# Setup of a fused transformer-like kernel merged into its first key groups, and the mixer's scale and shift rows held in PSUM

### What does this kernel compute?

```python
mod = (_silu(L0_c) @ L0_wmod).reshape(4, 6, 1, -1)
sa, ca, ga, sb, cb, gb = (mod[:, i] for i in range(6))
ga = (2 * (ga >= 0) - 1) * jnp.maximum(jnp.abs(ga), 0.25)      # gb likewise
h = _layernorm(x) * (1 + ca) + sa
# _L0_attn_ref: q, k, v = h @ W.T + b per head; features exp(q_or_k @ proj.T - diag - stab);
# kv = sum over the keys; out = (q' kv / normaliser) @ Wo.T + bo
x = x + ga * _L0_attn_ref(h, ...)
x = x + gb * _L0_ffn_ref(_layernorm(x) * (1 + cb) + sb, ...)   # experts
mod = (_silu(L1_c) @ L1_wmod).reshape(4, 6, 1, -1)             # second layer's six sections
x = x + ga * _L1_attn_ref(_layernorm(x) * (1 + ca) + sa, ...)  # mixer: long convolution
x = x + gb * _L1_ffn_ref(_layernorm(x) * (1 + cb) + sb, ...)
```

### Which lines change?

The function `modulation` and its barrier go away. Its work and the weight loads are spread over `attention`: some runs before the first group (`*_setup`), some at chosen steps of the order. Loads are issued from two queues (SyncE's and ScalarE's). The columns of shift and scale are turned on TensorE from SBUF where they were read back from DRAM. The gating of Wo moves from VectorE to GpSimd. The setup's buffers lie over buffers that are used later, so each engine waits at one step for the setup's end (`setup_over`). In the mixer's normalisation the scale and shift rows are copied to PSUM by ScalarE, and VectorE reads them there; the product -mean x rstd goes from VectorE to GpSimd.

```diff
-def modulation(c, a, mod_dram, stored):
-...
-        end_stage(c, used)
...
+        def setup_over(engine):
+
+            engine.wait_ge(mods_stored[0], 16)
+            engine.wait_ge(mods_stored[1], 16)
+            engine.wait_ge(out_gated, 1)
+
+        def sp_setup():
+            for l in range(2):
+                sp.dma_start(cs[l][:, :], a[f"L{l}_c"]).then_inc(ld_cond[l], 16)
+            sp.dma_start(*modulation_part(0, 0)).then_inc(ld_wmod[0], 16)
+            sp.dma_start(xt[:, 0], x_t[:, 0:G, :]).then_inc(ld_x[0], 16)
...
+            load_proj(sp, range(0, H, 2))
+            for n in range(1, PARTS):
+                sp.dma_start(*modulation_part(0, n)).then_inc(ld_wmod[n], 16)
+            sp.dma_start(xt[:, 1], x_t[:, G:2 * G, :]).then_inc(ld_x[1], 16)
...
+            sp.wait_ge(mod_step[0], 8)
+            sp.dma_start(mod_drams[0], mod[0][:, :, :]).then_inc(mods_stored[0], 16)
+            sp.wait_ge(mods_stored[0], 16)
+            mod_rows(sp, ga_row[:, :, :], mod_dram, GA, ld_gate)
...
+        def act_setup():
+            for n in range(3):
+                load_weight(act, n)
+            for l in range(2):
+                act.wait_ge(ld_cond[l], 16)
+                act.activation(sg[l][:, :], cs[l][:, :], ACT.Sigmoid).then_inc(sigmoid_done, 1)
+            load_proj(act, range(1, H, 2))
+            for n in range(3, 5):
+                load_weight(act, n)
+            act.wait_ge(ld_biases, 32)
+            act.wait_ge(columns_ready, 1)
...
+        def pe_setup():
...
+            modulation_product(0, 0)
+            for n in range(3):
+                turn_weight(n)
...
+        def pe_late_setup():
+            pe.wait_ge(mod_step[1], 2)
+            pe.wait_ge(ld_proj, 16 * H)
+            for i in range(NPAIR):
+                t = pe.transpose(ps[i // 4 * 4][:, i % 4 * P:i % 4 * P + P], blocks[:, i, :], c.ident[:, :])
+            t.then_inc(proj_turned, 1)
+            pe.wait_ge(columns_ready, 1)
+            for n in range(3, 5):
+                turn_weight(n)
+            for n in range(1, PARTS):
+                modulation_product(0, n)
...
+                if (name, part, i) == ("key", 1, 2):
+                    pool_gates()
+                elif (name, part, i) == ("query_out", 0, 0):
+                    setup_over(pool)
...
+                if (name, part, i) == ("load_again", 0, 0):
+                    sp.wait_ge(mod_step[1], 8)
+                    sp.dma_start(mod_drams[1], mod[1][:, :, :]).then_inc(mods_stored[1], 16)
+                    setup_over(sp)
...
+                if step == ("key", 4, 0):
+                    pe_late_setup()
+                elif step == ("key_exp", 0, 0):
+                    pe.wait_ge(feat_ready, 1)
+                    pe.wait_ge(mod_step[0], 5)
+                elif step == ("key", 0, 2):
+                    pe.wait_ge(weight_copied, 5)
+                    for n in range(PARTS):
+                        modulation_product(1, n)
...
+                if step == ("key", 4, 0):
+                    dve_late_setup()
+                    dve.wait_ge(ld_bv, 16)
+                elif step == ("key", 4, 2):
+                    dve_second_modulation()
+                elif step == ("key_sums", 0, 0):
+                    setup_over(dve)
...
+                if step == ("key_sums", 2, 0):
+                    setup_over(act)
...
@@ mixer @@
+                        pool.tensor_tensor(rs[:, u % 2, 2, :], rs[:, u % 2, 2, :], rs[:, u % 2, 1, :], ALU.mult).then_inc(shifts, 1)
...
+                    if g % BG == 0:
+                        b = g // BG
+                        act.wait_ge(ld_scale[b], 32)
+                        act.activation(ps[ROWS + b][:, 0:D], ca_row[:, b, :], ACT.Copy)
+                        act.activation(ps[ROWS + b][:, D:2 * D], sa_row[:, b, :], ACT.Copy).then_inc(rows_kept, 1)
...
-                    m = dve.tensor_tensor(view(h3[:, :, :], [1, G], [NT, D], at=g * G), at[:, g % NA],
-                                          view(sa_row[:, g // BG, :], [0, G], [1, D]), ALU.add)
+                    m = dve.tensor_tensor(view(h3[:, :, :], [1, G], [NT, D], at=g * G), at[:, g % NA], bank_row(g // BG, 1), ALU.add)
...
+                        dve.tensor_scalar(rs[:, u % 2, 2, :], mv[:, u % 2, :, 0], -1.0, None, ALU.mult)
...
-                        chain(scale(dve, 2 * u - 2))
-                        shift(2 * u - 2)
-                    if u < NU:
-                        dve.wait_ge(rstd, u + 1)
-                        dve.scalar_tensor_tensor(out=rs[:, u % 2, 2, :], in0=mv[:, u % 2, :, 0], scalar=-1.0, in1=rs[:, u % 2, 1, :],
-                                                 op0=ALU.mult, op1=ALU.mult).then_inc(shifts, 1)
-                    if u:
+                        chain(dve.tensor_tensor(xn, xn, bank_row(g // BG, 0), ALU.mult))
+                        shift(g)
```

More of the change, by code:

```diff
@@ L304, in attention_order, with attention @@
     return order
-def attention(c, a, x, hrow, logits_dram, logit_tops, mod_dram, acc):
+def attention(c, a, x, hrow, logits_dram, logit_tops, mod_drams, mods_stored, acc):
     nc = c.nc
@@ L310, in attention @@
     ps = c.ps
+    mod_dram = mod_drams[0]
     x_t = x.rearrange("b (n p) d -> p (b n) d", p=P)
@@ L336, in attention @@
         igb_row = sb("inverse_gate_rows", [P, 2, D])
[L337 to L344, removed]
@@ L429, in attention @@
+        columns = sb("shift_scale_columns", [P, 2, KH, B])
+        sa_col, ca_col = columns[:, 0], columns[:, 1]
         xt = sb("x_tiles", [P, 2, G, D])
-        xr = sb("x_again", [P, 2, G, D])
-        h2 = sb("expert_in", [P, G, D])
         st_ = sb("ln_stats", [P, 2, G, 6])
@@ L449, in attention, with tb @@
         kv = sb("kv_blocks", [P, NPAIR, 2 * VW])
+        tmp = ExitStack()
+        def tb(name, shape):
+            return c.sbuf(name, shape, stack=tmp)
+        mod = [tb(f"mod{l}", [B, 7, D]) for l in range(2)]
+        wo, bo_row, ga_row = tb("woT", [P, KH, D]), tb("bo_row", [P, D]), tb("ga_rows", [P, B, D])
+        wmod, sign, mag, csT, cs, sg = [[None, None] for _ in range(6)]
+        for l in (1, 0):
+            wmod[l] = tb(f"wmod{l}", [P, KH, 6 * D])
+            sign[l], mag[l] = tb(f"gate_sign{l}", [B, 2, D]), tb(f"gate_mag{l}", [B, 2, D])
+            csT[l] = tb(f"condT{l}", [P, KH, B])
+            cs[l], sg[l] = tb(f"cond{l}", [B, D]), tb(f"cond_sig{l}", [B, D])
+        nats = [tb(f"nat_{n}", [P, KH, D]) for n in ("Wk", "Wq", "Wv", "Wo", "Wr")]
+        blocks = tb("proj_blocks", [P, NPAIR, P])
+        tmp.close()
+        xr = sb("x_again", [P, 2, G, D])
+        h2 = sb("expert_in", [P, G, D])
+        h2T = sb("expert_inT", [P, KH, 512])
+        lg = sb("logits_piece", [EX, 512])
+        e_q = sb("query_features", [P, 2, H * J])
         es2 = sb("eps_kv_sum", [P, H, VW])
@@ L456, in attention @@
         oT = sb("outputT", [P, 2, KH, P])
+        e_k = sb("key_features", [P, TB, H * J])
         kvT = e_q[:, 0, 0:512]
@@ L472, in attention @@
         topped, x1_scaled = sem("logits_topped"), sem("x1_scaled")
+        ld_cond, ld_wmod, mod_step = sems("ld_cond", 2), sems("ld_wmod", 4), sems("mod_step", 2)
+        sigmoid_done, cond_turned, mod_product = sem("sigmoid_done"), sem("cond_turned"), sem("mod_product")
+        columns_turned, columns_ready = sem("columns_turned"), sem("columns_ready")
+        ld_biases, ld_bv, ld_bo, ld_gate, ld_proj = sem("ld_attn_biases"), sem("ld_bv"), sem("ld_bo"), sem("ld_attn_gate"), sem("ld_proj")
@@ new lines, in attention @@
+        ld_weight, ld_rows = sems("ld_attn_weight", 5), sems("ld_expert_rows", 2)
+        blocks_cleared, weight_turned, weight_copied = sem("blocks_cleared"), sem("weight_turned"), sem("weight_copied")
+        proj_turned, feat_ready, out_gated = sem("proj_turned"), sem("features_ready"), sem("out_gated")
+        sources = [a["L0_attn_Wk"], a["L0_attn_Wq"], a["L0_attn_Wv"], a["L0_attn_Wo"], a["L0_ffn_Wr"]]
+        rows = [((0, P), (P, P))] * 4 + [((0, EX),)]
+        turned_to = [wk, wq, wv, wo, wr]
@@ new lines, in attention, with expert_rows, modulation_part @@
+        weight_bank = (5, 6, 7, 5, 1)
+        PARTS = 3
+        product_bank = ((1, 2, 3), (0, 1, 4))
+        def expert_rows(b):
+            for dst, section in ((cb_row, CB), (sb_row, SB), (igb_row, IGB)):
+                sp.dma_start(dst[:, b % 2, :], everyone(mod_dram[b, section, :])).then_inc(ld_rows[b % 2], 16)
+        def modulation_part(l, n):
+            return wmod[l][:, :, n * 2 * D:(n + 1) * 2 * D], a[f"L{l}_wmod"].rearrange("(k p) n -> p k n", p=P)[:, :, n * 2 * D:(n + 1) * 2 * D]
@@ new lines, in load_weight, with load_proj @@
+        def load_weight(engine, n):
+            for i, (r, count) in enumerate(rows[n]):
+                engine.dma_start(nats[n][0:count, i, :], sources[n][r:r + count, :]).then_inc(ld_weight[n], 16)
+        def load_proj(engine, heads):
+            engine.wait_ge(blocks_cleared, 1)
+            for h in heads:
```

(180 more changed lines are left out.)

85 lines of the change are left out of this document (4 added, 81 removed).

### What does the profiler show before the change?

How to read it: one execution, slowest core, us unless ns; L and a number is a source line. 1 busy time by engine, 2 the same in 40 slices (tenths; PEclk the granted TensorE clock), 3 DMA queues, 4 the chain that set the end, 5 groups by cost and what they waited for, 6 DMA issues and landing times. The chain is left out here.

```text
span 2242.1 us, 30973 instructions
## 1 busy us (share of the span) xinstructions
PE 1768.3 (79%) x11257; PEld 1340.6 (60%) x11257; DVE 1473.7 (66%) x3403; ACT 780.0 (35%) x1461; POOL 828.1 (37%) x820
## 2 busy tenths in 40 slices
PE   3798999799979986962547889888899900697998
PEld 1466776577657765741226767667778700585776
DVE  2555796678668966745987686868541249556775
ACT  0232443244324432422513333433334313114553
POOL 0110254225412532455411334343445468102554
PEclk7787999799979988975568999999999955897999
DMA  3100011101110101015202555554657560452111
GB/s 106 38 19 29 11 59 42 57 11 59 42 57 11 52 30 40 31 51 164 28 18 76 133 138 136 135 151 120 166 140 202 134 187 0 114 160 54 48 48 57
DMA packets 239202, 176.67 MB, mean 79 GB/s; under 512 B 83292, under 2 KB 233796, under 8 KB 238924
## 3 DMA queue, kind: packets, MB, share of 16 engines
q1 hardware_dynamic: 212652, 146.27, 22.3%
q0 software_dynamic: 18432, 27.54, 5.7%
q10 hardware_dynamic: 7968, 0.89, 0.3%
HBM read 133.40 MB, written 41.26 MB: 78 GB/s over the span
## 5 line engine op out<-in xcount | busy, mean ns | idle before, releaser
L1345 PE MATMUL ps<-late,w 128*128 128x256 f32 x1536 | 363.6, 392 | 0.0
L1345 PEld LDWEIGHTS ps<-late,w 128*128 128x128 f32 x1536 | 294.0, 197 | 38.0 <-issue 0.4
L1225 POOL DMA_INDIRECT acc<-late,token_index x96 | 159.6, 1663 | 347.7 <-DVE late L1679 327.3
L1515 ACT ACTIVATE late<-ps,b_columns 128x256 f32<-128x256 f32 x384 | 160.8, 470 | 183.5 <-PE ps L1345 183.5
L538 POOL TENSOR_TENSOR numerators<-numerators,eps_kv_sum 128x272 f32<-128x272 f32 x64 | 48.7, 761 | 420.4 <-DVE numerators L938 419.9
L1679 DVE TENSOR_SCALAR late<-ps,gathered,inverse_sums 128x256 f32<-128x256 f32 x96 | 47.6, 538 | 157.7 <-PE ps L1369 153.1
L876 DVE TENSOR_REDUCE key_max<-ps 128x8 f32<-128x512 f32 x128 | 82.3, 683 | 80.0 <-PE ps L643 80.0
L1946 PE MATMUL ps<-h_by_channel,into 128*16 128x64 f32 x512 | 26.6, 228 | 131.8 <-DVE ps L1995 131.8
L709 PEld LDWEIGHTS ps<-kv_blocks,query_featuresT 128*128 128x128 f32 x1024 | 121.5, 195 | 1.0 <-issue 1.0
L709 PE MATMUL ps<-kv_blocks,query_featuresT 128*128 128x34 f32 x1024 | 122.0, 275 | 0.0
L1216 POOL DMA_INDIRECT gathered<-hrow,token_index x96 | 98.2, 1023 | 42.9 <-issue 28.9
(11 more groups left out here) (323 smaller groups left out, 4311.5 us busy)
## 6 DMA issues: line engine op xcount, KB each, us to landing
w<-in_L_ffn_W_dram SPq DMA_DIRECT2D x48, 1024.0 KB, 6.3
toeplitz_reversed<-kernel_dram SPq DMA_DIRECT2D x32, 512.0 KB, 3.9
w<-in_L_ffn_W_dram SPq DMA_DIRECT2D x48, 256.0 KB, 7.1
x_tiles<-in_L_attn_query_dram SPq DMA_DIRECT2D x16, 512.0 KB, 4.0
x_again<-in_L_attn_query_dram SPq DMA_DIRECT2D x16, 512.0 KB, 3.9
acc<-x_again SPq DMA_DIRECT2D x16, 512.0 KB, 2.9
hrow<-expert_in SPq DMA_DIRECT2D x16, 512.0 KB, 2.9
x_all<-acc SPq DMA_DIRECT2D x16, 512.0 KB, 8.5
```

The source lines that it names most:

```text
L1225: pool.indirect_dma_start(out=acc, out_offset=bass.IndirectOffsetOnAxis(idx[:, e // EG % 2, e % EG, t:t + 1], 0), in_=y[:, e % 3, t, :], i ...
L1345: m = pe.matmul(ps[HID[n % 3]][:, j % 2 * CAP:(j % 2 + 1) * CAP], w1[:, e % NW, j // 2 * KH + k, j % 2 * P:j % 2 * P + P], xgT[:, e % 2, k ...
L1515: m = act.activation(hT[:, e % 2, i, :], ps[HID[(4 * e + n) % 3]][:, i % 2 * CAP:(i % 2 + 1) * CAP], ACT.Gelu, bias=b1T[:, e * SK + i:e * ...
```

### How fast was the old version?

| | |
|---|---|
| time, median of 3 runs | 2252.92 us (2244.01 to 2252.92) |
| the profiled execution's own time | 2243.97 us |
| its span | 2242.1 us |
| mean granted TensorE clock | 0.862 |
| PE (TensorE) busy | 1768.3 us, 79% |
| DVE (VectorE) busy | 1473.7 us, 66% |
| ACT (ScalarE) busy | 780.0 us, 35% |
| POOL (GpSimd) busy | 828.1 us, 37% |

### What was expected?

The prediction took setup and mixer normalisation as stretches with no other engine's work hidden behind them, so savings come off the end: about 41 us plus about 21 us, 62 us from 2248, gives 2186 us, range 2166 to 2208.

### What happened to the run time?

The edit saved 2.5% of the run time.

| | before | after |
|---|---|---|
| time, median | 2248.47 us (2243.25 to 2252.92, 4 runs) | 2192.84 us (2188.54 to 2195.05, 4 runs) |
| ratio after to before | | 0.9751, 95% interval 0.9719 to 0.9783 |
| the profiled execution's own time | 2243.97 us | 2195.05 us |
| its span | 2242.1 us | 2193.2 us |
| mean granted TensorE clock | 0.862 | 0.869 |

What follows compares the result with a forecast made beforehand.

Steps and rivals of the forecast that it cites:

- The start of the first group: Setup: first rows in hT at 14 to 17 us, first feature product near 35 us, 50 us earlier.
- What is given back later: After the first feature product: 6 us of second-layer modulation on TensorE, some 3 us of VectorE work and setup-end waits.
- The mixer: Mixer's normalisation: a unit takes about 9.7 us instead of 12.65; seven units save about 21 us.
- One reading behind the forecast: Mixer's normalisation before: two GpSimd gates take 6.2 us, where three took 6.9 us with VectorE idle.
- The sum: Whole kernel: setup and mixer together save 62 us from 2248 us, giving 2186 us.
- The forecast slower end: First key groups: setup-end waits and inserted VectorE work stall over 62 us, mixer gains nothing; near 2265 us, slower 0.02.
- the setup where 41 were forecast: Setup: net gain of about 41 us, after what is given back later.

### Why the prediction came out right, and where it was off

**The main cause.** The kernel became 55.6 us faster (2248.47 to 2192.84 us) for two independent reasons. With the new setup alone it took 2215.66 us against 2244.47 for the kernel before on the same chip, with the new mixer alone 2222.37 us; the ratios 0.9862 and 0.990 multiply to 0.976, and the full change has 0.9751. The setup's gain is latency in series that was taken away: the first product with the attention features starts at 34.05 us instead of 84.77, and 28.3 of these 50.7 us are left at the sixth group of rows. The mixer's is that VectorE and GpSimd no longer stop each other: its normalisation takes 93.3 us instead of 113.1.

**The start of the first group: right.** The prediction put the scaled and transposed first rows at 14 to 17 us and the first product with the attention features near 35 us. They stood at 16.1 and 34.05 us, 56.4 and 50.7 us earlier than before. Between the two marks it had added 7 us for late setup work on TensorE; that took 5.7. How the 56.4 us divide between the barrier, the way of the sections through DRAM, the loads from a single queue and the work that moved behind the first rows was not measured.

**What is given back later: the term that was mis-sized.** The prediction took off 9 us behind the first feature product: 6 us for the second modulation on TensorE and 3 us for VectorE's work and the waits for the setup's end. The traces show 22.4 us (a lead of 50.7 us shrinks to 28.3 us at the sixth group of rows). TensorE's part was nearly right: 12 matmuls, 6.7 us, and the second group of rows, where they stand, is 7.0 us longer. The other part was 15.4 us where 3 were forecast: 7.0 and 5.4 us in the first and third groups and 3.2 us at the first batch's sums, less 0.2 us gained in between. The step that failed was to count VectorE's added work as time on an engine with slack. VectorE is busy only 45 and 62% of the two groups concerned, but it takes its instructions in order: 4.9 and 5.6 us of modulation in one go stood ahead of the next group's statistics, GpSimd computed the root of these before it squared the keys, and TensorE waited 5.1 and 6.7 us for the squares, in each of the five traced kernels that have these lumps. With the same work cut into pieces of 0.4 to 2 us between VectorE's other steps, no wait was over 1.1 us and the fifth group of rows began 12.3 us earlier. With the second layer's sections stored a group earlier, 3.5 us at the first batch's sums went too (81.5 to 78.05 us), and VectorE's idle time of 4.1 us there was gone, so VectorE had waited for a store that was issued too late.

**The mixer: right in size, half right in the cause.** The prediction had 9.7 us for a unit of eight tiles instead of 12.65, and 21 us in all; it came to 9.8 us and 19.8 us (113.1 to 93.3 us). It named two causes, the rows in PSUM and the small product gone from VectorE. Only the first works: with VectorE reading the rows from SBUF again, and everything else of the change kept, the normalisation took 112.9 us; with the rows in PSUM and the product back on VectorE it took 93.7 us. One reading behind the forecast was loose: three gates of GpSimd took 6.9 us not "with VectorE idle" but beside its statistics, which read one SBUF input each and held nothing up. The shift of 128x1024 values took 1.92 us in the mean with the rows in PSUM and 2.69 us with them in SBUF, and GpSimd's gate 2.35 and 2.82 us. The Trainium skill, "SBUF — State Buffer", section "Who interferes with whom", says that the ports which the two engines share are an exclusive lock, that a VectorE instruction with two SBUF inputs contends with a GpSimd instruction that reads SBUF, and that one with at most one SBUF input, outside the modes that use two ports, doesn't; the trace agrees, 6.2 us against 4.67 us for GpSimd's two gates, and 4.06 against 1.96 us for VectorE's shift beside them.

**The sum.** 62 us were forecast and 55.6 measured in the medians, with an interval of the ratio that stands for 49 to 63 us. That the time came within 7 us of the forecast 2186 is partly luck: the traces show 28 us for the setup where 41 were forecast and 20 for the mixer where 21 were, 48 together, and the medians lie nearer to 62 than that. The forecast slower end, stalls of the first groups that eat up the 62 us, has the right mechanism at a third of its size: 22 us.

**What stays open.** The two profiled executions lie 48.9 us apart, which is the traces' 28.2 and 19.8 us and little more; the medians say 55.6. Executions of the same kernel scatter over some 16 us (2236.26 to 2251.98 for the kernel before on one chip). Part of that has a place: from the sixth group of rows to the mixer's first load, where all these kernels run the same instructions, four of the eight traced executions took 1548.2 to 1548.6 us (the kernel before and the full change among them) and four took 1541.2 to 1541.6. In the stretch from 160 to 250 us behind the start of that group, the granted clock was 0.89 in the first four and 0.92 in the others. So 7 us between two single times can come from there; what decides it, and where the rest of the scatter lies, is not known. The 7.0 us of the first group are almost explained: 5.1 us of waiting, and 1.7 us because the 16 small matmuls behind the wait took 3.58 instead of 1.85 us. The kernel with both repairs, VectorE's work in pieces and the early store, was not run.

### What carries over to other kernels?

Work moved beside the main loop costs by its place in the queue of its engine, not by its engine's share of busy time: look at what stands behind it in the queue and who waits for that, and cut it into pieces no longer than the slack between two steps. A wait for the end of a phase costs the latency of the last store in it, so issue that store well ahead. Where VectorE and GpSimd work at the same time on SBUF, look whether their durations stretch together, and try one of VectorE's two inputs in PSUM before moving operations between engines.

### What did the runs show of the hardware?

- VectorE's product of 128x1024 values took 1.22 us with both inputs in SBUF and 1.21 us with one in PSUM. GpSimd's root ran beside it both times, and was held up only in the first case (2.55 us against 1.64). The place in PSUM costs this product nothing, and copying the two rows there took ScalarE 0.37 us each per batch.
- The hold-up hits tiny operations as hard as large ones: a product of 128x8 values on VectorE took 2.27 us and ended with GpSimd's operation on 128x1024. With the rows in PSUM it began later and took 1.14 us, but again ended with GpSimd's, since its own two inputs were still in SBUF. Even an operation with one SBUF input was held in this way once in each of two executions: the tensor_scalar on 128x8 values beside GpSimd's gates took 2.11 and 2.10 us (0.17 us else); why this one was is not shown.
- A wait can cost TensorE twice. The 16 small matmuls behind the wait of 5.1 us in the first group took 3.58 us, at a granted clock of 0.50, which is the level of 1.2 GHz; with VectorE's work in pieces the same 16 followed an idle time of 0.90 us and took 1.95 us at 1.00, the level of 2.4 GHz. But a long wait isn't needed for the slower level: the next 16 took 3.58 us at 0.50 in the kernel before too, behind 0.68 us of idle time.

```profile
42.20 3.58 PE L690 MATMUL ps<-head_sum,squares 128*128 128x8 f32 x16 [5.10 <-POOL squares L569]
```

```profile
38.13 1.95 PE L701 MATMUL ps<-head_sum,squares 128*128 128x8 f32 x16 [0.90 <-POOL squares L578]
```

```profile
91.61 3.58 PE L633 MATMUL ps<-head_sum,squares 128*128 128x8 f32 x16 [0.68 <-POOL squares L533]
```
